# Loading and transposing the index tables of a graph layer first, with the source table apart

## The diff under test

The semaphore that counts the cleared buffers is split: the two memsets of the index buffers have their own, and the loads of the indices wait for that one alone. The weights' loads wait for the other six memsets. The loads of the source list come before those of the destination list, each with its own semaphore; before, they stood in nearly the same order, but under one semaphore of seven loads. VectorE casts the source list once its three loads are in, and the destination list after its four. TensorE transposes the index lists ahead of the weights, the source list needing only the identity and the first cast; the two groups of transposes signal apart. GpSimd waits for the copy of the source table alone; TensorE, for both copies.

```diff
+        s_index_clear = sem("index_buffers_cleared")
-        s_iload = sem("indices_loaded")
+        s_srcload = sem("src_loaded")
+        s_dstload = sem("dst_loaded")
...
         @block.sync
         def _(sp):
-            sp.wait_ge(s_clear, 8)
+            sp.wait_ge(s_index_clear, 2)
...
-            for ck, ap in ((src_ck, src), (dst_ck, dst)):
-                (two loads, each .then_inc(s_iload, 16))
-            (one more load of src, two of dst, all s_iload)
+            for ck, ap, loaded in ((src_ck, src, s_srcload), (dst_ck, dst, s_dstload)):
+                (two loads, for src a third, each .then_inc(loaded, 16))
+            (two more loads of dst, s_dstload)
+            sp.wait_ge(s_clear, 6)
             sp.dma_start(w1aug[0:C + CE, :], W1[:, :]).then_inc(s_wload, 16)
...
         @block.gpsimd
-            nc.gpsimd.memset(src_ck[:, :, :], 0).then_inc(s_clear, 1)
-            nc.gpsimd.memset(dst_ck[:, :, :], -1).then_inc(s_clear, 1)
+            nc.gpsimd.memset(src_ck[:, :, :], 0).then_inc(s_index_clear, 1)
+            nc.gpsimd.memset(dst_ck[:, :, :], -1).then_inc(s_index_clear, 1)
...
             pool.wait_ge(s_idx, 1)        # as before, now the source table alone
...
         @block.tensor
+            pe.wait_ge(s_const, 1)
+            pe.wait_ge(s_ckf, 1)
+            for t in range(4):
+                tr = nc.tensor.transpose(ps_t[0][:, t * P:(t + 1) * P], src_ckf[:, t, :], ident[:, :])
+            tr.then_inc(s_idx_t, 1)
+            pe.wait_ge(s_ckf, 2)
+            for t in range(4):
+                tr = nc.tensor.transpose(ps_t[1][:, t * P:(t + 1) * P], dst_ckf[:, t, :], ident[:, :])
+            tr.then_inc(s_idx_t, 1)
             pe.wait_ge(s_wload, 16 * 8)
             pe.wait_ge(s_const, 17)
             nc.tensor.transpose(ps_a[0:H, 0:F], w1aug[:, :], ident[0:F, 0:F]).then_inc(s_w, 1)
-            pe.wait_ge(s_ckf, 2)
-            (the same eight transposes, one signal behind the last)
...
-            pe.wait_ge(s_idx, 1)
+            pe.wait_ge(s_idx, 2)
...
         @block.scalar
-            act.wait_ge(s_clear, 8)
+            act.wait_ge(s_clear, 6)
...
         @block.vector
-            dve.wait_ge(s_iload, 16 * 7)
+            dve.wait_ge(s_srcload, 16 * 3)
             nc.vector.tensor_copy(src_ckf[:, :, :], src_ck[:, :, :]).then_inc(s_ckf, 1)
+            dve.wait_ge(s_dstload, 16 * 4)
             nc.vector.tensor_copy(dst_ckf[:, :, :], dst_ck[:, :, :]).then_inc(s_ckf, 1)
             dve.wait_ge(s_idx_t, 1)
-            nc.vector.tensor_copy(src_idx[:, :], ps_t[0][:, 0:CHUNKS])
+            nc.vector.tensor_copy(src_idx[:, :], ps_t[0][:, 0:CHUNKS]).then_inc(s_idx, 1)
+            dve.wait_ge(s_idx_t, 2)
             nc.vector.tensor_copy(dst_of[:, :], ps_t[1][:, 0:CHUNKS]).then_inc(s_idx, 1)
-            dve.wait_ge(s_idx, 1)
+            dve.wait_ge(s_idx, 2)
```

More of the change, by code:

```diff
@@ L288, in _ @@
         def _(sp):
-            sp.wait_ge(s_clear, 8)
+            sp.wait_ge(s_index_clear, 2)
             rows = CHUNKS - CB - 3 * P
-            for ck, ap in ((src_ck, src), (dst_ck, dst)):
-                sp.dma_start(ck[:, 0:3, :], ap[0:3 * P * P].rearrange("(t p f) -> p t f", t=3, p=P)).then_inc(s_iload, 16)
-                sp.dma_start(ck[0:rows, 3, :], ap[3 * P * P:LAST_EDGES + TWICE].rearrange("(p f) -> p f", p=rows)).then_inc(s_iload, 16)
-            sp.dma_start(src_ck[rows:rows + CB - 1, 3, :], src[LAST_EDGES:E].rearrange("(p f) -> p f", f=P)).then_inc(s_iload, 16)
+            for ck, ap, loaded in ((src_ck, src, s_srcload), (dst_ck, dst, s_dstload)):
+                sp.dma_start(ck[:, 0:3, :], ap[0:3 * P * P].rearrange("(t p f) -> p t f", t=3, p=P)).then_inc(loaded, 16)
+                sp.dma_start(ck[0:rows, 3, :], ap[3 * P * P:LAST_EDGES + TWICE].rearrange("(p f) -> p f", p=rows)).then_inc(loaded, 16)
+                if ap is src:
+                    sp.dma_start(src_ck[rows:rows + CB - 1, 3, :], src[LAST_EDGES:E].rearrange("(p f) -> p f", f=P)).then_inc(loaded, 16)
             sp.dma_start(dst_ck[rows:rows + 1, 3, TWICE:P],
-                         dst[LAST_EDGES + TWICE:LAST_EDGES + P].rearrange("(o f) -> o f", o=1)).then_inc(s_iload, 16)
+                         dst[LAST_EDGES + TWICE:LAST_EDGES + P].rearrange("(o f) -> o f", o=1)).then_inc(s_dstload, 16)
             sp.dma_start(dst_ck[rows + 1:rows + CB - 1, 3, :],
-                         dst[LAST_EDGES + P:E].rearrange("(p f) -> p f", f=P)).then_inc(s_iload, 16)
+                         dst[LAST_EDGES + P:E].rearrange("(p f) -> p f", f=P)).then_inc(s_dstload, 16)
+            sp.wait_ge(s_clear, 6)
             sp.dma_start(w1aug[0:C + CE, :], W1[:, :]).then_inc(s_wload, 16)
```

## What the kernel has to compute

```python
x, src, dst, edge_attr = ...        # (100000, 64), (50000,), (50000,) sorted, (50000, 32)
msg = jnp.concatenate([x[src], edge_attr], axis=1) @ W1 + b1       # (50000, 128)
agg = jax.ops.segment_sum(msg, dst, num_segments=100000)
y   = jnp.concatenate([x, agg], axis=1) @ W2 + b2                  # (100000, 64)
out = layernorm(x + y)                                             # over the 64 columns
```

## Where the time went without the edit

| | before |
|---|---|
| time, median of 3 runs | 1060.72 us (1060.39 to 1062.67) |
| the profiled execution: its time, its span | 1064.26 us, 1062.4 us |
| TensorE matmuls busy | 692.7 us (65%) |
| VectorE, ScalarE, GpSimd busy | 411.8, 388.4, 397.0 us |
| gathers: busy, idle before them, of it behind TensorE's transposes | 388.4, 560.6, 432.5 us |
| TensorE busy and granted clock, 55 to 75 us | 10.26 us, 1.00 |
| TensorE busy and granted clock, 100 to 140 us | 25.21 us, 0.75 |
| TensorE busy and granted clock, 400 to 600 us | 134.01 us, 0.75 |

### One profiled run, no edit

How to read it: one execution, slowest core, us unless ns; L and a number is a source line. 1 busy time by engine, 2 the same in 40 slices (tenths; PEclk the granted TensorE clock), 3 DMA queues, 4 the chain that set the end, 5 groups by cost and what they waited for, 6 DMA issues and landing times. The chain is left out here.

```text
span 1062.4 us, 26175 instructions
## 1 busy us (share of the span) xinstructions
PE 692.7 (65%) x8182; PEld 609.6 (57%) x8183; DVE 411.8 (39%) x945; ACT 388.4 (37%) x2014; POOL 397.0 (37%) x422
## 2 busy tenths in 40 slices
PE   2255665776667566577577577757756756679865
PEld 2244664665566466466466466646645745578754
DVE  3464343344234333334333333533333432347442
ACT  0011442344245244244334334533433533355321
POOL 6646244244343434433433433343343343620000
PEclk9996787788688678768777767876776876688655
DMA  2112232223233323222322322332232232223101
GB/s 54 26 26 48 63 88 66 65 72 88 58 81 85 80 65 85 68 65 69 82 67 71 81 58 72 100 81 58 73 84 58 75 85 57 65 76 85 46 21 41
DMA packets 171918, 71.39 MB, mean 67 GB/s; under 512 B 64737, under 2 KB 165615, under 8 KB 171888
## 3 DMA queue, kind: packets, MB, share of 16 engines
q1 hardware_dynamic: 107728, 51.75, 16.8%
q0 software_dynamic: 12544, 12.87, 6.4%
q10 hardware_dynamic: 51616, 6.41, 3.8%
HBM read 45.37 MB, written 25.60 MB: 67 GB/s over the span
## 5 line engine op out<-in xcount | busy, mean ns | idle before, releaser
L424 POOL DMA_INDIRECT feat<-in_x,src_idx x392 | 388.4, 991 | 560.6 <-PE ps_t L449 432.5
L534 PE MATMUL ps_y<-z_window,onehot 128*128 128x64 bf16 x5292 | 290.1, 211 | 282.1 <-issue 280.3
L534 PEld LDWEIGHTS ps_y<-z_window,onehot 128*128 128x128 bf16 x5292 | 239.2, 110 | 347.6 <-issue 337.1
L650 ACT ACTIVATE square<-ps_y 128x64 bf16<-128x64 f32 x784 | 162.7, 239 | 475.9 <-PE ps_y L525 474.9
L901 DVE TENSOR_TENSOR onehot<-node_of_col,dst_in_group 128x2304 bf16<-128x2304 bf16 x98 | 133.2, 1359 | 369.3 <-PE ps_y L525 348.7
L650 ACT ACTIVATION_READ_ACCUMULATOR square<-ps_y 128x1 f32 x784 | 159.4, 223 | 0.0
L525 PE MATMUL ps_y<-wx,x_t 128*128 128x128 f32 x784 | 154.6, 358 | 5.1 <-issue 5.1
L525 PEld LDWEIGHTS ps_y<-wx,x_t 128*128 128x128 f32 x784 | 134.1, 258 | 8.4 <-issue 8.2
L457 PE MATMUL ps_z<-wz,feat_t 97*128 97x64 f32 x784 | 102.3, 288 | 5.0 <-issue 2.7
L615 ACT ACTIVATE feat_t<-ps_t 97x512 f32<-97x512 f32 x98 | 60.6, 626 | 120.0 <-remote 83.7
L457 PEld LDWEIGHTS ps_z<-wz,feat_t 97*128 97x128 f32 x784 | 100.1, 207 | 6.1 <-issue 4.6
(11 more groups left out here) (146 smaller groups left out, 254.9 us busy)
## 6 DMA issues: line engine op xcount, KB each, us to landing
xin<-in_x SPq DMA_DIRECT2D x97, 192.0 KB
out<-yout SPq DMA_DIRECT2D x97, 192.0 KB
xin<-in_x SPq DMA_DIRECT2D x99, 64.0 KB
out<-yout SPq DMA_DIRECT2D x99, 64.0 KB
feat<-in_x,src_idx POOLq DMA_INDIRECT x392
feat<-in_edge_attr ACTq DMA_DIRECT2D x97, 64.0 KB
z<-in_src SPq DMA_DIRECT2D x1, 192.0 KB
z<-in_dst SPq DMA_DIRECT2D x1, 192.0 KB
```

Source lines behind the costliest of these rows:

```text
L424: nc.gpsimd.indirect_dma_start(out=feat[h][:, feat_at(k) + c, 0:C], out_offset=None, in_=x[:, :], in_offset=bass.IndirectOffsetOnAxis(ap=s ...
L534: nc.tensor.matmul(ps_y[h][:, col:col + C], onehot[h][:, slot, a, :], z_window[h][:, slot, part * C:(part + 1) * C], start=False, stop=False)
L650: sq = nc.scalar.activation(square[:, q, :], ps_y[h][:, q * C:(q + 1) * C], ACT.Square, accum_out=sumsq[:, h, q:q + 1])
```

## Expected

The prediction took the kernel, where the change acts, to be bound by its setup, headed by the first gather. 1060.7 - 4.9 (earlier gather) + 0.5 (clock) = 1056.3 us, range 1051 to 1061.5.

## On the chip

Run time stayed within half a per cent, down by 0.33%.

| | before | changed |
|---|---|---|
| time, median of 20 runs each | 1061.43 us (1056.9 to 1065.52) | 1058.21 us (1055.13 to 1061.1) |
| ratio to before, 95% interval | | 0.9967 (0.9953 to 0.9981) |
| the profiled execution: its time, its span | 1064.26, 1062.4 us | 1060.71, 1058.9 us |

The changed kernel is faster by 0.33%, 3.2 us between the medians. Two executions of one kernel differ by up to 9 us, so a difference between two single traces says less than this ratio.

A forecast was written before the change was run, and what follows sets the result against it.

The forecast's parts named there:

- Step 1: Setup: index loads start 2.1 us earlier, GpSimd's constants become the bound, first gather at about 9.5, 4.9 us earlier.
- Step 2: VectorE's setup chain behind the weights moves by about 4 us, but the path runs through ScalarE's stall instead.
- Step 3: ScalarE's stall from 27 to 54.5 us, called remote, is instruction code coming in only once the gathers pause.
- Step 4: ScalarE's stall ends a fixed number of gathers after the first one and moves with it by 4.9 us.
- Step 5: After the stall TensorE paces everything; the 4.9 us offset is carried to the end, less 0.5 for the clock.
- The other side: Stall doesn't move; earlier gathers hold back one more code load on a pacing engine, +8.1 us: 1063.9 us; slower 0.09.

## Review

### Why the prediction was right in its time and wrong in its mechanism

**The main cause.** The kernel became faster by 0.33% (1061.43 to 1058.21 us, ratio 0.9967, 0.9953 to 0.9981) because the gathers start earlier: the first at 9.99 instead of 14.39 us. That shift of 4.4 us arrives whole at the end of the setup, where the 41st gather starts at 78.98 and 78.95 instead of 83.38 and 83.35 us, two executions of each. With the first gather put back to 15.19 us and all the rest of the change kept, the 41st gather was back at 83.65 us and the gain was no longer clear of zero (0.9985, 0.9967 to 1.0003; 1061.33 us against 1059.39 for the changed kernel on the same chip). With VectorE's work on weights and bounds put back by 3.9 us and the gathers left early, all of it stayed (0.994, 0.9911 to 0.9968). A smaller part for the earlier tables isn't ruled out, since the kernel with late gathers was still 1.9 us under the kernel before by its median.

**The time.** 1056.3 us was forecast, 4.4 under the 1060.7 that were known. Measured were 1058.21 us, 3.2 under the larger sample's 1061.43. The interval of the ratio spans 2.0 to 5.0 us, so 4.4 is inside it. That the number came out is in part luck: it was carried through a stall whose cause was wrong and which did not move as forecast (steps 3 and 4).

**Step 1: the first gather starts at about 9.5, bound by GpSimd's last constant.** It was 9.99, bound by the source table. The term was put at 4.9 us and measured 4.4. What was mis-sized is the cast: the source table was to be ready "by about 8", with no term for a longer cast than the 0.43 us of the kernel before; the list was in at 4.44 instead of the 5.5 assumed, but the cast took 3.43 us, to 7.87, and the table was ready at 9.71. The cast now starts among GpSimd's longer constants and ended 0.29 us after the long one of 1.50 us (6.08 to 7.58); in the kernel before it ran from 8.48 on, beside constants of 0.45 us and less. In the five traces in which the loads come early the cast took 3.25 to 3.43 us. The Trainium skill, page "SBUF — State Buffer", section "Who interferes with whom", says that casts and copies of VectorE in a 2-port mode and GpSimd take a shared pair of ports as an exclusive lock, and that the loser blocks for the whole instruction. The trace agrees as far as it goes: the cast ended just behind a GpSimd instruction, having taken 3.0 us longer than in the kernel before. Which mode the cast ran in, and that the constants were what held it, no run here shows. The loss was small, since GpSimd's own last constant ended at 9.45: the gather, which follows its releaser by 0.28 us here (9.71 to 9.99), could have started some 0.3 us earlier (an estimate).

**Step 2: VectorE's chain on the weights and bounds isn't on the path.** As far as was tested, right: 3.9 us of copies put into it cost nothing. With them ScalarE's stall ended at 44.00 us, though, so they moved more than the chain.

**Step 3: ScalarE stands still until 54 us because instruction code comes in late, once the run of gathers pauses.** Wrong, and this is the step that failed. ScalarE and GpSimd waited for TensorE, and TensorE's signals were late because gathers ran back to back: the trace has the signal for the first round's first messages at 54.28 us, 19.0 us behind the end of their row. What was right in this step is that the run of gathers holds something up. With the third round's gathers held until TensorE had finished the first round's messages, ScalarE's third copy came at 35.30 instead of 54.37 us and the kernel at 0.9883 of the kernel before (0.9863 to 0.9904), against 0.9964 without the hold on the same chip. In the kernel before the same hold moved the copy from 54.52 to 39.81 us and gave 0.9949 (0.9921 to 0.9976). Code was not what came in: no packet of the instruction queues came from 42 to 56 us of the changed kernel's trace, and none from 0 to 41 us with the gathers held, where ScalarE went on at 35.30.

**Step 4: the stall ends a fixed number of gathers after the first, and moves with it.** Not so in single executions: the copy that ends it stood at 54.52 and 59.50 us before and at 54.37 and 50.23 changed, where a fixed shift would have given 4.4 each time. The forecast of the sum held all the same, since a stall that ended later didn't move the end of the setup. Why that end is so steady is not settled. TensorE's granted clock doesn't set it: from some 33 to 73 us it was 1.00 in the first execution of each kernel and 0.50 in the second, and the 41st gather kept its place within 0.03 us. In each kernel's execution whose stall ended first, before at 54.5 and changed at 50.2, VectorE's small steps at the end of the block tables, which follow each other 0.2 us apart elsewhere, had waits of 0.5 to 1.3 us between them; that gave part of the time back.

**Step 5: TensorE paces the rest and the offset is carried to the end, less 0.5 us for the clock.** By the medians 1.2 of the 4.4 us were lost on the way, and single executions stray further. Against the first trace of the kernel before, the first trace of the changed kernel was 4.4 us ahead at the 41st gather, 4.1 at the first block, 2.3 at 213 us, and by its gathers stayed 1.8 to 2.1 ahead up to 957 us; the second was 4.4 ahead at the 41st gather and 5.0 at 957. In the loops the granted clock changes between its two levels, 1.2 and 2.4 GHz, about once in 10 us, and from the rounds around 200 us on it changes at the same points of the rounds in all of these traces: the change nearest 950 us came at 952.6 us in the kernel before, at 950.6 and 947.6 in the two traces of the changed kernel, which is 2.0 and 5.0 us earlier, as the gathers there are. So the offset and the clock's pattern go together; which of the two follows the other was not tested. That TensorE is what carries the offset was not tested either.

**The other side.** A slower kernel was to come from a gather that holds back another load of code. No such load was seen; but long runs of gathers do hold TensorE's signals back, and the loss from it stood in both kernels: holding the third round's gathers gave 0.51% in the kernel before.

### What to carry to other kernels

A wait that the profile calls remote is to be looked up in the program first: the semaphore it waits for names the engine, and that engine's rows may show its work done long before its signal arrives. When GpSimd gathers ahead of need with row-wise indirect DMAs, look at what TensorE does meanwhile; here it was worth 0.8% in the changed kernel, and 0.5% in the kernel before, to let TensorE finish a short chain that others wait for before the gathers went on. And when work is moved to an earlier place, read the price of each step from what runs at that place: the cast cost 3.43 us there and 0.43 where it had been.

### What the runs showed of the hardware

- While GpSimd issues indirect DMAs of 128 rows of 256 bytes every 1.25 us, TensorE's small matmuls come in ones and twos about 0.7 us apart, where otherwise they follow each other within 0.05 us: 62 matmuls in 11.1 us with eight gathers, 96 in the 8.5 us behind them. Of 408 gaps of 0.4 to 2.2 us, 378 lay within the bursts of gathers. In the loops no run took the gathers away, so this much is a coincidence in time.
- In the setup TensorE's rows looked undisturbed under the gathers, but their signals came late, and later the longer the gathers ran: 5 us under the first sixteen gathers, 13.6 and 19.0 us further on (ScalarE at 54.37, for a row that ended at 35.24). The transposes that ended at 22.69, under the first ten gathers, were signalled at 22.71. With the gathers held, the same signals came 0.02 us behind the rows, and ScalarE started at 35.30 while the second half of the same matmuls ran. Whether the work or only the signal is late, and by what path gathers reach TensorE, stays open.
- A cast of 128x512 from int32 to float on VectorE took 3.25 to 3.43 us from 4.5 us on, beside GpSimd's constants of up to 1.50 us, and 0.43 us at 8.48 us, beside those of 0.45 us and less. That one caused the other was not tested.
- Each kernel's setup ended at its own place whether TensorE's granted clock was 1.00 or 0.50 in it (from some 33 to 73 us): the 41st gather came at 83.38 and 83.35 us before the change, at 78.98 and 78.95 us behind it.
